# Mixture-of-experts layer in 27 tiles of 128 slots, each expert's weights split once and kept in DRAM as two fp16 parts

## The chip, the core and the metric

One NeuronCore of a Trainium2 chip runs one program. The metric is the device time of one execution in microseconds; the kernel before took 1913.81 us (median of 3 runs, 1913.32 to 1914.93). The core has a matrix engine (PE), a vector engine (DVE), an activation engine (ACT), a general engine (POOL, which here also issues DMAs and takes powers) and a sync engine (SP, which here only issues DMAs). Each runs its own list of instructions in order, and they wait for each other by semaphores.

## The reference

A graph layer on 1250 nodes (10 tiles of 128) with 1024 features and 20,000 edges, all in float32:

```python
xn = layernorm(x)
x  = x + graph_net(xn, src, dst) + linear_attention(xn)      # two SAGE layers; K = 2 key/value sets
h  = layernorm(x)
logits = h @ router_w.T + router_b
top2, idx = top_k(logits, 2);  w = softmax(top2)
out = 0
for e in range(8):                                           # 512 hidden features per expert
    cw  = sum(where(idx == e, w, 0))
    y   = gelu(h @ w1[e].T + b1[e]) @ w2[e].T + b2[e]
    out = out + y * cw
x  = x + layernorm(out + h) * ln_w + ln_b
```

## The kernel before

Every float32 matrix product is made of three fp16 ones: each operand is split into a high part (the value rounded to fp16) and a low part (the rest), and high·high, high·low and low·high are added in PSUM. ACT writes the high part of a weight block, DVE the low part. A block is 128 x 1024 float32 (512 KB); four pairs of blocks are one batch (`batch_load`, `convert`), and the two SBUF buffers called `stage` take the blocks from DRAM.

The stages follow each other on PE: keys and values, queries, `wo` (the output projection; on the side POOL scatters the edge table, 6 indirect DMAs called `place` per node tile), `z` and `s` (node features by two weight matrices, with the adjacency matrix built between), `a` (aggregation over the adjacency, 8 chunks, `a_chunk` on PE and `h_chunk` on ACT and DVE), `z1` (10 chunks), `f` (10 chunks, `f_body`, ends with the second layernorm and the router's logits). Two products that read the same node tile are 48 matmuls of 512 columns. PE, ACT and DVE walk the chunks of a stage in step; in each stage some weight batches for the next are loaded and split.

Then comes the routing: DVE ranks the (node, expert) pairs, and each expert gets its slots in a list, rounded up to whole groups of 256. There are 17 groups whatever the router says (2500 pairs in groups of 256, plus one for each of 8 experts). For each group, in `expert_group`: POOL gathers 2 x 128 rows of `y` by an indirect DMA (`gather`), PE turns them (16 transposes), ACT and DVE split them; PE makes the first product (96 matmuls of 256 columns, lines 1145 to 1147, weights standing still and the nodes moving), ACT takes the Gelu with `b1` as a column, ACT and DVE split it, PE makes the second product (48 matmuls of 512 columns, lines 1159 to 1161), DVE adds the bias and the router's weight (`yo`), and POOL adds the rows into `sums` by an indirect DMA (`add_rows`), one after the other.

The weights of a group's expert are loaded again for every group: 8 blocks in float32 (SP, `group_load`, line 459) through four staging buffers, each split by ACT (line 1405) and DVE (line 2060) into one half of `wslot` while the other half is in use. So the order of one group is: load of a block, high part, low part, and the buffer is free for the next load. After the last group the sums are loaded back, normalised and stored (`end_body`, `finish`).

Of the kernel before, what the change touches and what calls it, by code (L numbers as in the profile page):

```python
# [31 lines left out]
P = 128  # L32
# [26 lines left out]
MOE_GROUPS = TOP * N // (2 * P) + EXPERTS  # L59
MOE_TILES = 2 * MOE_GROUPS  # L60
# [16 lines left out]
def program(nc, x, edge_src, edge_dst, weights, rows, cols, b1col, router, router_b, b2, out):  # L77
    x_t = x.rearrange("(t p) d -> p t d", p=P)
    out_t = out.rearrange("(t p) d -> p t d", p=P)
    with ExitStack() as ctx:  # L80
# [8 lines left out]
        sum_d = sum_rows[0:NP, :].rearrange("(t p) d -> p t d", p=P)  # L89

# [11 lines left out]
        r1, r2 = region(4 * KC * NP), region(4 * KC * NP)  # L102
        r_adj = region(2 * T * NP)
# [18 lines left out]
        acc = put("acc", [P, T, D], F32, r2)  # L122
# [3 lines left out]
        stage = put("stage", [P, 2, D], F32, r_stage)  # L126

        ident = small("ident", [P, P])
        colv = small("colv", [P, 4, KC])
        b1c = small("b1c", [P, EXPERTS * 4])  # L130
# [38 lines left out]
        w = Work(r_adj, r_slot)  # L169
# [5 lines left out]
        w = Work(r2, r_adj)  # L175
# [22 lines left out]
        w = Work(r_adj, r_slot)  # L198
# [18 lines left out]
        w = Work(r_adj, r_slot)  # L217
# [29 lines left out]
        w = Work(r_adj, r_slot)  # L247
# [5 lines left out]
        mgroup = w("mgroup", [P, 2, MOE_GROUPS])  # L253
# [20 lines left out]
        w = Work(r1, r2)  # L274
        xg = w("xg", [P, 2, 2, D])
        xT_hi_t = w("xT_hi", [P, 2, KC, 2 * P], F16)
        xT_lo_t = w("xT_lo", [P, 2, KC, 2 * P], F16)
        gelu_hi = w("gelu_hi", [P, 4, 2 * P], F16)
        gelu_lo = w("gelu_lo", [P, 4, 2 * P], F16)
        g32 = w("g32", [P, 2, 2 * P])  # L280
        w = Work(r_adj, r_slot)
        yo = w("yo", [P, 2, 2, D])
        b2_bc = w("b2_bc", [P, 2, D])

        expert_i = w("expert_i", [P, MOE_GROUPS], I32)
# [8 lines left out]
        stage2 = w("stage2", [P, 2, D])  # L294
        b2_cw = w("b2_cw", [P, 2, D])

        x1in = put("x1in", [P, T, D], F32, r_slot + 2 * 4 * 4096)
        assert r_slot + 2 * 4 * 4096 + 4 * T * D <= r_stage + 2 * 4 * D
        w = Work(r1, r2)
        fin = w("fin", [P, 2, D])  # L300
# [7 lines left out]
        names = """x_in0 x_in1 x_in2 x_in3 first_in0 first_in1 first_in2 first_in3 ln0_nmr consts_in cols_in const_made rank_step minus_out edge_tot edge_placed  # L308
# [1868 lines left out]
```

## Time and profile before

| what | value |
|---|---|
| median of 3 runs | 1913.81 us |
| the profiled execution | 1911.63 us, its span 1910.1 us |
| PE busy | 1743.3 us, 91% of the span |
| DVE, ACT, POOL busy | 1076.3, 621.0, 492.3 us |
| moved by DMA | 227.73 MB, 119 GB/s over the span |

The profile's own execution is 2.18 us below the median. Busy PE time is modelled, since matmuls overlap: a matmul of 512 columns is listed at 0.38 us while the next starts 0.215 us later, so stages are read by starts and by waits. The rows of the section below are of this execution.

### The profile page before, as it was taken

What the parts mean: (1) busy time and instruction counts of PE and PEld (TensorE: products, weight loads), DVE (VectorE), ACT (ScalarE), POOL (GpSimd) and SP (SyncE); (2) the same over time, 40 slices, a digit from 0 to 9 for tenths busy, and PEclk for the clock granted to TensorE, in tenths of its full rate; (3) what the DMA queues carried; (4) which work ended last, traced back from release to release, by engine and by line L of the source; (5) the groups of instructions that cost most, each with busy time, mean ns of one, the idle gap of its engine ahead of it and who ended that gap; (6) DMA issues with size and microseconds to landing.
All of it is one profiled execution on the core that took longest, in us unless ns stands there. A gap on an engine that the chain in (4) does not pass through costs nothing.

```text
span 1910.1 us, 28693 instructions
## 1 busy us (share of the span) xinstructions
PE 1743.3 (91%) x10156; PEld 959.4 (50%) x10156; DVE 1076.3 (56%) x2066; ACT 621.0 (33%) x840; POOL 492.3 (26%) x438
## 2 busy tenths in 40 slices
PE   7999999999999999999999999999588988889860
PEld 3454444444555444555555444444365666556630
DVE  6666868755677334787643212333556566565628
ACT  4442323323355201333301110001145556555520
POOL 2212111278544476000000001232212222122212
PEclk9999999999999999999999999999889999999985
DMA  5210101202010243112221111243268877887774
GB/s 227 74 62 24 45 23 45 78 24 67 23 45 22 89 136 113 45 38 85 78 75 54 55 44 67 110 151 113 88 232 275 242 235 256 275 275 235 234 225 187
DMA packets 67472, 227.73 MB, mean 119 GB/s; under 512 B 12352, under 2 KB 12608, under 8 KB 67392
## 3 DMA queue, kind: packets, MB, share of 16 engines
q1 hardware_dynamic: 41040, 147.05, 21.3%
q0 software_dynamic: 26352, 79.63, 14.5%
q8 instruction: 49, 0.80, 0.2%
q14 instruction: 31, 0.25, 0.0%
HBM read 176.53 MB, written 50.11 MB: 119 GB/s over the span
## 4 chain that ended last, share of the span: by engine, by line
PE 64%; DMA 11%; DVE 9%; issue 7%; ACT 5%; POOL 3%; DVEq 0%; ACTq 0%; SPq 0%; POOLq 0%
PE ps L748 13%; PE ps L749 13%; PE ps L750 13%; DMA stage<-in_weights 7%; PE ps L996 4%; PE ps L758 2%; PE ps L1084 2%; PE ps L1085 2%; PE ps L975 2%; PE ps L980 2%; ACT wslot L1405 2%; DVE wslot L2060 2%; POOL bucket_rows L546 2%; PE ps L807 1%; PE ps L948 1%
## 5 line engine op out<-in xcount | busy, mean ns | idle before, releaser
L748 PE MATMUL ps<-wslot,act_hi 128*128 128x512 f16 x1280 | 486.9, 380 | 3.0 <-DVE act_lo L1497 1.5
L749 PE MATMUL ps<-wslot,act_hi 128*128 128x512 f16 x1280 | 486.4, 380 | 0.0
L750 PE MATMUL ps<-wslot,act_lo 128*128 128x512 f16 x1280 | 486.4, 380 | 0.0
L2060 DVE SCALAR_TENSOR_TENSOR wslot<-stage,wslot 128x1024 f16<-128x1024 f32 x128 | 153.5, 1223 | 137.3 <-ACT wslot L1405 137.1
L750 PEld LDWEIGHTS ps<-wslot,act_lo 128*128 128x128 f16 (+1 forms) x1280 | 125.5, 98 | 152.2 <-issue 1.9
L748 PEld LDWEIGHTS ps<-wslot,act_hi 128*128 128x128 f16 (+1 forms) x1280 | 125.5, 98 | 143.2 <-issue 4.5
L749 PEld LDWEIGHTS ps<-wslot,act_hi 128*128 128x128 f16 (+1 forms) x1280 | 125.5, 98 | 139.3 <-issue 1.4
L546 POOL DMA_INDIRECT bucket_rows<-pay,idx x157 | 168.6, 1074 | 49.9 <-issue 45.5
L1405 ACT ACTIVATE wslot<-stage 128x1024 f16<-128x1024 f32 x128 | 130.9, 1048 | 93.5 <-DMA stage<-in_weights 93.5
L1145 PE MATMUL ps<-xT_hi,wslot 128*128 128x256 f16 x544 | 152.0, 279 | 6.3 <-ACT g L1394 5.9
L1146 PE MATMUL ps<-xT_lo,wslot 128*128 128x256 f16 x544 | 151.6, 279 | 0.0
L1147 PE MATMUL ps<-xT_hi,wslot 128*128 128x256 f16 x544 | 151.3, 278 | 0.0
L713 POOL DMA_INDIRECT sums<-yo,sum_i x34 | 59.4, 1747 | 348.2 <-DVE yo L2071 251.6
L539 POOL TENSOR_TENSOR nrm<-ssq,half_pow 128x8 f32<-128x8 f32 x40 | 78.2, 1956 | 238.7 <-DVE ssq L1693 238.4
L1159 PE MATMUL ps<-wslot,gelu_hi 128*128 128x512 f16 x272 | 103.2, 379 | 4.3 <-DVE gelu_lo L2052 4.2
L1161 PE MATMUL ps<-wslot,gelu_lo 128*128 128x512 f16 x272 | 103.1, 379 | 0.0
L1160 PE MATMUL ps<-wslot,gelu_hi 128*128 128x512 f16 x272 | 103.1, 379 | 0.0
L1452 DVE SCALAR_TENSOR_TENSOR wslot<-stage,wslot 128x1024 f16<-128x1024 f32 (+1 forms) x80 | 94.3, 1219 | 11.9 <-ACT wslot L1185 11.8
L1185 ACT ACTIVATE wslot<-stage 128x1024 f32 (+1 forms) x80 | 80.0, 1045 | 58.3 <-DMA stage<-in_weights 58.3
L1252 ACT ACTIVATE k_hi<-kb 128x512 f16<-128x512 f32 x40 | 25.2, 630 | 180.2 <-DVE kb L1710 180.2
L996 PE MATMUL ps<-act_hi,wslot 128*128 128x512 f16 (+1 forms) x384 | 82.5, 339 | 0.0
L758 PE MATMUL ps<-ident,xg 128*128 128x128 f32 x272 | 40.6, 298 | 38.8 <-DVE xT_lo L2042 36.4
(308 smaller groups left out, 2885.3 us busy)
## 6 DMA issues: line engine op xcount, KB each, us to landing
stage<-in_weights SPq DMA_DIRECT2D x208, 512.0 KB, 5.2
b_bc<-in_b SPq DMA_DIRECT2D x17, 512.0 KB, 9.9
sums<-yb POOLq DMA_DIRECT2D x11, 512.0 KB, 4.7
xin<-in_x SPq DMA_DIRECT2D x10, 512.0 KB, 5.8
xin<-in_x POOLq DMA_DIRECT2D x10, 512.0 KB, 4.9
mixed<-mo POOLq DMA_DIRECT2D x10, 512.0 KB, 3.7
xm<-mixed POOLq DMA_DIRECT2D x10, 512.0 KB, 4.2
y<-yb POOLq DMA_DIRECT2D x10, 512.0 KB, 4.1
```

Of the source, the lines that this page charges most:

```text
L546: pool.indirect_dma_start(out=bucket_rows, out_offset=bass.IndirectOffsetOnAxis(ap=idx[:, n:n + 1].bitcast(U32), axis=0), in_=pay[:, n, :] ...
L748: pe.matmul(ps[:, b, :], lh, w_at(s, pos, 0, 0, 512), start=(pos == 0), stop=False)
L749: pe.matmul(ps[:, b, :], lh, w_at(s, pos, 1, 0, 512), start=False, stop=False)
L750: m = pe.matmul(ps[:, b, :], ll, w_at(s, pos, 0, 0, 512), start=False, stop=(pos == KC - 1))
L996: m = pe.matmul(ps[:, bank + n, 0:w_], lhs, rhs[:, k, c0:c0 + w_], start=(k == 0 and n_pass == 0), stop=(k == KC - 1 and n_pass == 2))
L1145: pe.matmul(o, w_at(slot, k, 0, f * P, P), rh, start=(k == 0), stop=False)
L1146: pe.matmul(o, w_at(slot, k, 0, f * P, P), rl, start=False, stop=False)
L1147: m = pe.matmul(o, w_at(slot, k, 1, f * P, P), rh, start=False, stop=(k == KC - 1))
L1159: pe.matmul(ps[:, 4 + b, :], gh, wh, start=(k == 0), stop=False)
L1160: pe.matmul(ps[:, 4 + b, :], gh, wl, start=False, stop=False)
L1405: act.activation(wslot[:, 8 * (1 - par) + 4 * j + f, 0, :], t, ACT.Copy, scale=SW)\
L2060: dve.scalar_tensor_tensor(at(1), t, SW, at(0), ALU.mult, ALU.subtract)\
```

## The change

- The list of slots is cut into 27 tiles of 128 (2500 pairs in tiles of 128, rounded down, plus 8), and each expert's slots are rounded up to 128.
- The expert weights are split once, before the routing: 32 steps (`prep`) of two blocks each, 5 in `wo`, 8 in `a`, 10 in `z1`, 9 in `f`. A step loads two blocks in float32 (1 MB), ACT and DVE write both parts, and SP stores them to `expert_w` in DRAM (1 MB). One pair of buffers serves a stage, so the steps of a stage follow each other: store, next load, ACT, DVE.
- An expert's 8 blocks come back as one DMA of 4 MB in fp16 (`expert_load`) into one of three places (`expert_slots`). Expert 0 is loaded when all steps are stored, 1 and 2 while the routing runs, the others when the last tile of the expert three before is done (`y_evac` against a table value). The conversions and loads per group are gone, and batch 10 of `convert` with them.
- In a tile the first product has the nodes standing still and the weights moving (24 matmuls of 512 columns); so its result has nodes as rows, DVE adds `b1` as a row, and PE turns the Gelu's output (4 transposes, `turn_gelu`). PE's order is first product of t, transposes of t+1, second product of t-1 (24 matmuls of 512), Gelu transposes of t. The place of a tile's expert is a register read from a table in SBUF (`tile_value`).
- The 27 tiles are written out, not looped. The SBUF regions are moved so that the three places fit; DVE computes three small tables more.

```diff
-MOE_GROUPS = TOP * N // (2 * P) + EXPERTS
-MOE_TILES = 2 * MOE_GROUPS
+MOE_TILES = TOP * N // P + EXPERTS
+SLOTS = 3
+WO_PREP, AGG_PREP, Z_PREP, PREPS = 0, T // 2, T // 2 + KC, 4 * EXPERTS
+F_PREP = Z_PREP + T
...
+            def prep_load(bufs, s):
+                for k in range(2):
+                    sp.dma_start(bufs[0][:, k, :], weights[8 * DENSE + 2 * s + k]).then_inc(S[f"block_io{k}"], 16)
+            def prep_store(bufs, s):
+                for k in range(2):
+                    sp.wait_ge(S["prep_lo"], 2 * s + k + 1)
+                    sp.dma_start(expert_w[2 * s + k], bufs[1][:, k].rearrange("p a d -> p (a d)"))\
+                        .then_inc(S[f"block_io{2 + k}"], 16)
...
+            sp.wait_ge(S["s_ready"], KC)
+            prep_load(agg_bufs, AGG_PREP)
+            for s in range(AGG_PREP, Z_PREP):
+                prep_store(agg_bufs, s)
+                if s + 1 < Z_PREP:
+                    prep_load(agg_bufs, s + 1)
...
+            def expert_load(e):
+                to = 8 * ((e + 1) % SLOTS)
+                sp.dma_start(expert_slots[:, to:to + 8].rearrange("p b h d -> p b (h d)"),
+                             expert_w[8 * e:8 * e + 8].rearrange("b p d -> p b d")).then_inc(S["ew_in"], 16)
...
+            for e in range(SLOTS, EXPERTS + 1):
+                done = sp.value_load(ends_i[0:1, e - SLOTS:e - SLOTS + 1], min_val=1, max_val=MOE_TILES)
+                sp.wait_ge(S["y_evac"], done)
+                if e < EXPERTS:
+                    expert_load(e)
+                    expert_made(e)
...
+            def prep(bufs, s):                      # ACT
+                for k in range(2):
+                    act.wait_ge(S[f"block_io{k}"], prep_full(s + 1))
+                    act.wait_ge(S[f"block_io{2 + k}"], prep_full(s))
+                    act.activation(bufs[1][:, k, 0, :], bufs[0][:, k, :], ACT.Copy, scale=SW).then_inc(S["prep_hi"], 1)
...
+            def prep(bufs, s):                      # DVE
+                for k in range(2):
+                    dve.wait_ge(S["prep_hi"], 2 * s + k + 1)
+                    dve.scalar_tensor_tensor(bufs[1][:, k, 1, :], bufs[0][:, k, :], SW, bufs[1][:, k, 0, :], ALU.mult,
+                                             ALU.subtract).then_inc(S["prep_lo"], 1)
...
+            chunk_loop(dve, z1_body)
+            for k in range(2):
+                dve.wait_ge(S[f"block_io{2 + k}"], prep_full(F_PREP))
...
+            for t in range(MOE_TILES):              # PE
+                first_product(t, at[t])
+                if t + 1 < MOE_TILES:
+                    turn(t + 1)
+                    at.append(tile_value(pe, tile_p, t + 1))
+                if t > 0:
+                    second_product(t - 1, at[t - 1])
+                turn_gelu(t)
+            second_product(MOE_TILES - 1, at[-1])
```

On PE, in the expert stage, before: the end of a group's first product, the eight transposes of the next group's second half, and the second product (`xg` are gathered rows, `wslot` weights).

```order
L1146 MATMUL ps<-xT_lo,wslot 128x256
L1147 MATMUL ps<-xT_hi,wslot 128x256
L758 MATMUL ps<-ident,xg 128x128 x8
L1159 MATMUL ps<-wslot,gelu_hi 128x512
L1160 MATMUL ps<-wslot,gelu_hi 128x512
L1161 MATMUL ps<-wslot,gelu_lo 128x512
```

And now, from the end of a tile's second product to the next tile's first (`g` is the Gelu's output, `tile_u` and `tile_p` the tables).

```order
L1235 ISA
L1235 MATMUL ps<-expert_slots,gelu_hi 128x512
L1236 MATMUL ps<-expert_slots,gelu_lo 128x512
L1245 MATMUL ps<-ident,g_168 128x128 x4
L403 TENSOR_LOAD tile_u
L403 ISA x2
L1220 ISA
L1220 MATMUL ps<-expert_slots,xT_hi 128x512
L1221 ISA
L1221 MATMUL ps<-expert_slots,xT_hi 128x512
L1222 MATMUL ps<-expert_slots,xT_lo 128x512
```

All products have 512 columns now, two register reads per tile stand in PE's list, and two of three matmuls have a register instruction ahead of them for the address.

On DVE, in the loop of stage `a` (`tg` and `s` are the scaled sum and the node features, `act_lo` the low part), before:

```order
L1880 TENSOR_TENSOR tg<-ps,dinv 128x1250
L1883 SCALAR_TENSOR_TENSOR s_132<-s_132,tg 128x1250
L1887 ISA
L1887 SCALAR_TENSOR_TENSOR act_lo<-s_132,act_hi 128x1250
L1879 REGISTER_ALU
L1880 TENSOR_TENSOR tg<-ps,dinv 128x1250
```

and now:

```order
L1974 TENSOR_TENSOR tg<-ps,dinv 128x1250
L1977 SCALAR_TENSOR_TENSOR s_134<-s_134,tg 128x1250
L1981 ISA
L1981 SCALAR_TENSOR_TENSOR act_lo<-s_134,act_hi 128x1250
L1541 ISA
L1542 SCALAR_TENSOR_TENSOR agg_prep_out<-agg_prep_in,agg_prep_out 128x1024
L1541 REGISTER_ALU
L1542 SCALAR_TENSOR_TENSOR agg_prep_out<-agg_prep_in,agg_prep_out 128x1024
```

Two low parts of a `prep` step stand behind each chunk, and the next chunk's `tg` stands behind them.

On SP, in stage `z1`, before: two blocks of a dense batch.

```order
L387 ISA
L387 DMA stage<-in_weights 128x1024
L386 REGISTER_ALU
L387 ISA
L387 DMA stage<-in_weights 128x1024
```

and now, from one chunk to the next, where a dense batch's blocks come in too:

```order
L477 DMA expert_w<-z_prep_out 128x2048 x2
L471 DMA z_prep_in<-in_weights 128x1024 x2
L413 DMA stage<-in_weights 128x1024 x2
L477 DMA expert_w<-z_prep_out 128x2048 x2
L471 DMA z_prep_in<-in_weights 128x1024 x2
```

Each pair of stores waits for DVE's low parts, and the loads of the next step and of the dense batch wait behind them on SP.

## Rows read from the trace of the kernel before

**Rows 1.** The page's head.

```profile
span 1910.1 us, 28693 instructions
```

**Rows 2.** Windows (a, z1, f, routing, experts): PE, PEld, DVE, ACT, POOL busy; PEclk, DMA, GB/s.

```profile
960.00:1052.00 92.00, 92.00 (x529) 51.76 (x528) 40.32 (x23) 10.02 (x8) 4.75 (x9) 1.00 0.18 63
1052.00:1156.00 104.00, 104.00 (x484) 47.18 (x482) 24.55 (x21) 18.02 (x18) 1.58 (x3) 1.00 0.16 56
1156.00:1361.00 205.00, 203.96 (x1168) 100.04 (x1166) 67.58 (x83) 17.79 (x18) 49.70 (x55) 1.00 0.28 105
1361.00:1400.00 39.00, 9.97 (x122) 8.44 (x119) 26.05 (x83) 5.85 (x6) 12.37 (x19) 0.61 0.43 153
1400.00:1844.00 444.00, 399.18 (x2701) 269.90 (x2699) 259.24 (x296) 249.28 (x330) 94.75 (x60) 0.98 0.80 254
```

**Rows 3.** Chain that ended last, two groups' steps: start us, us, what.

```profile
1598.44 8.41 DMA stage<-in_weights
...
1624.76 10.01 DMA stage<-in_weights
```

**Rows 4.** Timeline of PE, first and last expert matmul: start us, us, operation.

```profile
1400.61 0.42 PE L1145 MATMUL ps<-xT_hi,wslot 128*128 128x256 f16 x1
...
1843.21 0.38 PE L1161 MATMUL ps<-wslot,gelu_lo 128*128 128x512 f16 x1
```

**Rows 5.** Timeline of ACT, stage z1: two chunks' high parts.

```profile
1062.83 1.02 ACT L1353 ACTIVATE z_hi<-ps 128x1024 f16<-128x1024 f32 x1 [6.05 <-PE ps L750]
1073.19 1.02 ACT L1353 ACTIVATE z_hi<-ps 128x1024 f16<-128x1024 f32 x1 [9.34 <-PE ps L750]
```

**Rows 6.** Chain, stage f: eight float32 transposes on PE.

```profile
1185.31 0.87 PE ps L758 x8
```

**Rows 7.** Groups by line, expert stage: busy us, mean ns, idle before.

```profile
L2060 DVE SCALAR_TENSOR_TENSOR wslot<-stage,wslot 128x1024 f16<-128x1024 f32 x128 | 153.5, 1223 | 137.3 <-ACT wslot L1405 137.1
...
L1405 ACT ACTIVATE wslot<-stage 128x1024 f16<-128x1024 f32 x128 | 130.9, 1048 | 93.5 <-DMA stage<-in_weights 93.5
...
L2071 DVE SCALAR_TENSOR_TENSOR yo<-ps,cw_y,b_cw 128x512 f32<-128x512 f32 x68 | 46.2, 741 | 7.0 <-PE ps L1161 7.0
```

**Rows 8.** Instructions of line 1816, DVE's register reads: ns min/median/max.

```profile
L1816 DVEq TENSOR_LOAD <-block_i x128: 296/302/895, 766.5 to 942.5; - x128
```

**Rows 9.** Chain that ended last, behind the experts.

```profile
1851.13 5.86 DMA sums<-yo,sum_i
...
1857.40 4.34 DMA acc<-sums
```

**Rows 10.** Timeline of POOL, stage wo, while two stage blocks are loading.

```profile
667.31 0.96 POOL L546 DMA_INDIRECT bucket_rows<-pay,idx  x1 [0.30 <-issue]
669.94 1.44 POOL L546 DMA_INDIRECT bucket_rows<-pay,idx  x1 [1.68 <-DMA bucket_rows<-pay,idx]
```

**Rows 11.** Timeline of DVE, end of stage wo.

```profile
720.10 1.24 DVE L1788 TENSOR_TENSOR mo<-mo,xin 128x1024 f32<-128x1024 f32 x1 [1.11 <-DMA xin<-in_x]
721.26 2.35 DVE L1452 SCALAR_TENSOR_TENSOR wslot<-stage,wslot 128x1024 f32 x2
```

**Rows 12.** Who waited for whom on PE: total us, times, longest.

```profile
PE ps L748 <- DVE wslot L1452: 0.5, 1, 0.5
```

**Rows 13.** Timeline of DVE, stage a, one chunk.

```profile
1020.69 1.46 DVE L1880 TENSOR_TENSOR tg<-ps,dinv 128x1250 f32<-128x1250 f32 x1 [4.56 <-PE ps L980]
...
1025.34 1.46 DVE L1887 SCALAR_TENSOR_TENSOR act_lo<-s,act_hi 128x1250 f32 x1 [1.59 <-ACT act_hi L1343]
1031.26 1.46 DVE L1880 TENSOR_TENSOR tg<-ps,dinv 128x1250 f32<-128x1250 f32 x1 [4.45 <-PE ps L980]
```

**Rows 14.** DMA issues: KB each, median us to landing.

```profile
sums<-yb POOLq DMA_DIRECT2D x11, 512.0 KB, 4.7
...
x1in<-x SPq DMA_DIRECT2D x1, 5120.0 KB, 19.0
...
s<-selfT POOLq DMA_DIRECT2D x8, 625.0 KB, 4.1
```

More of the change, by code:

```diff
@@ new lines, in _ @@
+            prep_store(wo_bufs, 4)
+            for i in range(1, 4):
+                pair_load(7, i)
+            batch_load(8)
+            pair_load(9, 0)
+            sp.wait_ge(S["s_ready"], KC)
[4 more added lines that the diff above has]
+                    prep_load(agg_bufs, s + 1)
+            sp.wait_ge(S["h_lo"], KC)
+            sp.wait_ge(S["dcol_ready"], 1)
@@ new lines, in add_rows @@
+            def add_rows(t):
+                pool.wait_ge(S["y_evac"], t + 1)
+                if t > 0:
+                    pool.wait_ge(S[f"yo_out{1 - t % 2}"], 16 * ((t + 1) // 2))
+                pool.indirect_dma_start(
+                    out=sum_rows, out_offset=bass.IndirectOffsetOnAxis(ap=sum_i[:, t:t + 1].bitcast(U32), axis=0),
+                    in_=yo[:, t % 2, :], in_offset=None, compute_op=ALU.add).then_inc(S[f"yo_out{t % 2}"], 16)
+            for t in range(4):
+                gather(t)
@@ L725, in _ @@
+            for t in range(MOE_TILES):
+                if t + 4 < MOE_TILES:
+                    gather(t + 4)
+                add_rows(t)
             pool.wait_ge(S["bias_in"], 16 * 2)
@@ L1165, in _, with turn, block_of, first_product @@
-            turn(0, 0, 0, 0)
-            turn(0, 0, 1, 0, bank=6)
-            group_loop(pe, expert_group)
+            def turn(t):
+                pe.wait_ge(S[f"xg_in{t % 4}"], 16 * (t // 4 + 1))
+                if t > 0:
+                    pe.wait_ge(S["xT_lo"], t)
+                transposes(1, xg[:, t % 4, :]).then_inc(S["x_T"], 1)
+            def block_of(at, k, part, c0):
+                return expert_slots[:, ds(8 * at + k, 1), part, c0:c0 + 512].rearrange("p a d -> p (a d)")
+            def first_product(t, at):
+                pe.wait_ge(S["w_made"], tile_value(pe, tile_u, t))
+                pe.wait_ge(S["xT_lo"], t + 1)
+                if t > 0:
+                    pe.wait_ge(S["g_biased"], t)
+                for k in range(KC):
+                    xh, xl = xT_hi_t[:, t % 2, k, :], xT_lo_t[:, t % 2, k, :]
+                    wh, wl = (block_of(at, k // 2, part, (k % 2) * 512) for part in (0, 1))
+                    pe.matmul(ps[:, 0, :], xh, wh, start=(k == 0), stop=False)
+                    pe.matmul(ps[:, 0, :], xh, wl, start=False, stop=False)
+                    m = pe.matmul(ps[:, 0, :], xl, wh, start=False, stop=(k == KC - 1))
+                m.then_inc(S["g_ready"], 1)
@@ new lines, in turn_gelu @@
+            def turn_gelu(t):
+                pe.wait_ge(S["g_gelu"], t + 1)
+                if t > 0:
+                    pe.wait_ge(S["g_lo"], t)
+                for k in range(4):
+                    m = pe.matmul(ps[:, 5, k * P:(k + 1) * P], g32[:, t % 2, k * P:(k + 1) * P], ident[:],
+                                  start=True, stop=True, is_transpose=True)
+                m.then_inc(S["g_T"], 1)
+            turn(0)
+            pe.wait_ge(S["experts_made"], 1)
+            at = [tile_value(pe, tile_p, 0)]
@@ L1843, in z_body @@
             def z_body(c, j, conv):
+                if c == 0:
+                    for k in range(2):
+                        dve.wait_ge(S[f"block_io{2 + k}"], prep_full(AGG_PREP))
                 if c < Z_FIRST:
@@ L2081, in _ @@
+            turned(0)
+            dve.wait_ge(S["experts_made"], 1)
+            for t in range(MOE_TILES):
+                expert_tile(t)
+            weighted(MOE_TILES - 1)
             dve.wait_ge(S["x_in2"], 48)
```

420 lines of the change are left out of this document (201 added, 219 removed).

## The prediction, made before the changed kernel ran

> **What bounds the kernel now.** I read the windows by stage first, then the chain that ended last, then PE's timeline at both ends of the expert stage, and last the engines' timelines in the stages into which the change puts work. The reader is to see two different kernels in one. From `a` to `f` PE is busy almost without a gap (92.00 of 92 us in `a`, 104.00 of 104 in `z1`, 203.96 of 205 in `f`) at the full clock, while DMA is used at 0.16 to 0.28 there [rows 2]. In the expert stage PE is busy 399 of 444 us and DMA at 0.80 [rows 2], and the chain passes in each group through a weight load of 8 to 10 us; two groups' loads start 26.3 us apart [rows 3]. So the experts are bound by loading and splitting weights, with PE not far behind, and the stages ahead of them by PE alone. A wait put into those stages is paid in full; transfers there are free only as long as nothing waits for them.
>
> **The experts on PE.** First expert matmul 1400.61, last 1843.21: 442.6 us for 17 groups [rows 4]. Afterwards no block is split here, so PE's own work should set the pace. In `z1` a chunk of 48 matmuls of 512 columns takes 1073.19 - 1062.83 = 10.36 us, 0.216 each [rows 5]; eight float32 transposes take 0.87, 0.109 each [rows 6]. A tile has 24 + 24 matmuls of 512 columns and 8 + 4 transposes: 10.36 + 1.31 = 11.67 us, and 27 tiles 315. At the ends: the first tile has nothing between its product and the Gelu (0.8) and begins at the low clock (the routing's window has 0.61 [rows 2]; about 1.4), the last one's Gelu parts have no cover (1.7), and it has no next tile to turn (-0.87): 318.
>
> What should be hidden in a tile: DVE's bias row and low part of the Gelu (512 columns, 0.74 each), `yo` (1024 columns, 1.48) and `xT_lo` (1024 columns like a block's low part, 1.22), 4.2 us by [rows 7], and about as much on ACT. Each has a product of 5.2 us between its input and the matmul that needs it: the transposes of t+1 stand ahead of the second product of t-1, and the Gelu of t behind it. POOL has one gather and one add per tile, against two of each per group now. Expert loads: the 5 MB of `x1in` landed in 19.0 us, 276 GB/s [rows 14], so 4 MB want 15.2 us, against some 3.4 tiles or 39 us per expert, and a place comes free two experts early.
>
> New on PE's own queue are two register reads per tile. No row shows one on PE. On DVE one takes 0.302 us [rows 8], with the register instructions behind it about 0.5, so 54 of them cost between 0 (issued while queued matmuls run) and 27 us. I take 8, nearer to hidden, since each stands behind transposes that can still be running. The address instructions ahead of two matmuls in three I cost at nothing, between 0 and 5; they would stand under 0.216 us of matmul.
>
> The Trainium skill's page "DMA: Bandwidth & Descriptors" (Latency and other measured facts) gives a register load from SBUF a floor of about 600 ns; the row on DVE is half of that, so here the measurement decides. By the page's figure, all exposed, the term would be an estimated 32 us. Against that, "TensorE: Matmul & The Clock Gate" (Architectural detail) gives PE a queue of 64, by which most of it would be covered; no row here shows PE's queue around such a read.
>
> So the stage takes 318 + 8 = 326 us, a gain of 117 (between 97 and 125).
>
> **Routing and end.** DVE's added table instructions come behind the gathers' issue, and the first gather is waited for anyway; loads of experts 1 and 2 now share the DMA with that gather. 0, between -3 and +4. At the end: today the last two adds follow one another, and from the last matmul to the last landing (1851.13 + 5.86 = 1856.99) pass 13.8 us [rows 4, 9]. Then only one add is left: matmul 0.38, `yo` 1.48, issue 0.6, landing 5.9, together 8.3. Gain 5.5. What follows is unchanged.
>
> **The price in `wo`.** PE starts `z` when the last dense block is split: DVE's pair at 721.26 [rows 11], for which PE waits 0.5 us [rows 12]. That pair waits for `xin` [rows 11], which POOL issues between its scatters, so POOL's delay is PE's delay. While two blocks (1 MB) load, one scatter waits 1.68 us for an earlier one [rows 10]. The change sends 2 MB more after chunks 1, 3, 5 and 7, so bursts of 3 MB instead of 1. I take 1.5 to 2 us for each of the first three, and 3 for the fourth, which meets the last `xin`: 8 us. Bounds: 0, if the scatters pass between the blocks, and 20, if each of 10 MB costs 2 us. DVE's and ACT's own work (2 x 1.22 and 2 x 1.05 us, [rows 7]) lies in their idle time here.
>
> **The price in `a`, `z1` and the start of `f`.** 18 steps follow each other through one pair of buffers per stage, and DVE and ACT walk in order, so a late step holds the next chunk's evacuation. I work out a step's cycle, from the end of one second low part to the next. A block of `sums` sent right behind one of `y` lands after 4.7 us [rows 14]; at 276 GB/s a block takes 1.9 us, so two cost 3.8 and some 1.4 are latency (with half a us between the two issues). Four transfers (two stores, the first sent 1.2 us ahead, and two loads): 1.4 + 7.6 - 1.2 = 7.8; then ACT 1.05, DVE 1.22 [rows 7], hops 0.4: 10.5 to 10.7 us. In `z1` a chunk is 10.36; three of the ten steps have 1 MB of dense weights more, which mostly falls into the 2.5 us in which the DMA waits for ACT and DVE: +1 each. In `a` a chunk is 1031.26 - 1020.69 = 10.57 [rows 13], and 625 KB of `s` per chunk share the DMA: 11.5, or 12.8 if nothing overlaps.
>
> The chain: chunk 4 of `a` reaches DVE at 1020.69, chunk 0 therefore near 978; `tg` to the end of `act_lo` takes 6.1 [rows 13], the two low parts 2.45: first step done at 987. 17 cycles more: 7 x 11.5 + 10 x 10.7 + 3 = 190.5, so 1177.5; stores landed 4.3 later, DVE's wait for them ahead of `f` ends, and its first add 1.2 later: 1183. PE wants that add for the second chunk of `f`, 1156 + 20.5 = 1176.5 [rows 2]. Late by 6.5. With 12.8 and 11.6 as cycles it is late by 25. I take 12. Inside `a` and `z1` PE works on two chunks' slack, so a slip shows only where it adds up, at `h_lo` between the stages and at `f`. Bounds: 0, and, if four transfers took 4.7 each one after another, a cycle of 20: 154. In `f` a chunk has 20.5 us, twice a cycle: 0, between 0 and 5; and the 4 MB of expert 0 lie under the routing.
>
> **The sum.** -117 - 5.5 + 8 + 12 = -102.5, on the profiled execution of 1911.63 (span 1910.1 [rows 1]): 1809.1; the median lay 2.2 above it: 1811.
>
> **Rivals.**
> - *Everything added is hidden.* For it: DMA shares of 0.16 to 0.28 in these stages, and a cycle that is a chunk's length. Against it: POOL's scatters in `wo` already wait. Register reads 0, early stages 3: -125 - 5.5 + 3 = -127.5, 1786.
> - *Register reads are exposed on PE and the slow cycles hold.* -98 - 5.5 + 8 + 25 = -70.5, 1843. For it: PE has never had such a read here.
> - *The ring doesn't run ahead*, so the change doesn't do what it says: each expert's 15.2 us stand in PE's path, 8 x 15.2 = 122 against the gain and the 20 us ahead of it: 1933. Against it: a place is free for two experts' tiles before its load is needed.
> - *Slower, by the step chain alone:* the expert stage gains 122, and from 18 us per cycle on (987 + 17 x 18 + 5.5 - 1176.5 = 122) the chain through DVE in `a` and `z1` takes it all back. At 20 us: -122.5 + 154 + 8 = +39.5, 1953. For it: one buffer pair, so store, load and both splits never overlap. Against it: it needs transfers of 4.7 us that do not overlap, while the pair of `y` and `sums` does.
>
> **Chances.** My forecast 0.63, all hidden 0.15, exposed reads with slow cycles 0.14, ring 0.04, chain 0.04. The last two are slower; all others are faster by far more than 0.2% (3.8 us, about what a measurement of this kernel can tell from no change). So faster 0.93, same 0.01, slower 0.06. The range from 1782 to 1858 covers the first three with the unknown terms' nearer bounds (wo 20, cycles up to 13.5); some 0.15 lies outside, most above.
>
> **What would show it.** In the profile after: PE's spacing between first products of neighbouring tiles (11.7, with reads up to 12.7); no wait of PE on DMA in the experts; the start of `z` later by POOL's delay; DVE's idle time in `a` and `z1` ending on ACT's high parts that wait for `prep_in`, and its wait on `expert_w` ahead of `f`. I am wrong if tiles take over 13 us, or if `f` begins its second chunk over 40 us late.

## The result, and the profile after

The changed kernel took 1801.82 us (median of 4 runs, 1798.67 to 1804.13) against 1914.37 for the kernel before (1913.32 to 1916.48): a ratio of 0.941, 95% interval 0.939 to 0.943. The forecast was 1811, with a range from 1782 to 1858. Its profiled execution took 1802.07 us, with a span of 1800.6 against 1910.1 [rows 1]: 109.5 us less, where the sum said 102.5.

The windows of the changed kernel answer to [rows 2]; `wo`, of which [rows 10 to 12] speak, stands first (columns: window, its length, busy time of PE, PEld, DVE, ACT, POOL, granted clock of PE, DMA share, GB/s):

```profile
646.00:734.00 88.00, 75.55 (x344) 33.29 (x343) 38.89 (x33) 14.79 (x14) 61.18 (x58) 0.98 0.65 223
...
970.00:1062.00 92.00, 92.00 (x521) 51.33 (x520) 54.99 (x36) 23.84 (x22) 4.75 (x9) 0.98 0.61 211
1062.00:1168.00 106.00, 106.00 (x497) 48.38 (x495) 50.03 (x43) 39.13 (x39) 1.58 (x3) 1.00 0.71 253
1168.00:1374.00 206.00, 204.95 (x1173) 100.47 (x1170) 81.53 (x95) 31.36 (x30) 51.16 (x55) 1.00 0.58 205
1374.00:1413.00 39.00, 7.75 (x107) 6.53 (x104) 24.09 (x89) 4.79 (x5) 11.00 (x18) 0.53 0.81 306
1413.00:1733.00 320.00, 314.31 (x1588) 161.78 (x1588) 100.65 (x107) 84.83 (x108) 61.66 (x48) 0.98 0.64 189
```

The work moved as the diff says: in `a`, `z1` and `f` the DMA share went from 0.16 to 0.28 up to 0.58 to 0.71, and PE stayed busy there throughout. The expert stage is now PE's (314 of 320 us). What is worse is the first row: from 646 to 734 us, in `wo`, PE was busy for 75.55 of 88 us; in the kernel before the same stretch has 87.54.

The two ends of the expert stage on PE's timeline (answers to [rows 4]), with the start at the low clock, 0.43 us from matmul to matmul:

```profile
1414.57 0.61 PE L1220 MATMUL ps<-expert_slots,xT_hi 128*128 x1 [2.59 <-DVE xT_lo L2150]
1414.96 0.63 PE L1221 MATMUL ps<-expert_slots,xT_hi 128*128 x1
...
1738.79 0.38 PE L1236 MATMUL ps<-expert_slots,gelu_lo 128*128 x1
```

And DVE's evacuation of two neighbouring tiles, which gives the length of a tile (its idle time ends on PE's product each time):

```profile
1709.31 1.28 DVE L2159 SCALAR_TENSOR_TENSOR yo<-ps,cw_y,b_cw 128x1024 f32<-128x1024 f32 x1 [2.90 <-PE ps L1236]
1720.98 1.28 DVE L2159 SCALAR_TENSOR_TENSOR yo<-ps,cw_y,b_cw 128x1024 f32<-128x1024 f32 x1 [2.90 <-PE ps L1236]
```

A tile is 11.67 us, to the hundredth what 48 matmuls and 12 transposes come to. The stage is 1738.79 - 1414.57 = 324.2 us instead of 442.6.

What PE waited for in the changed kernel (us in total, times, longest), at the first tile and in the `wo` loop:

```profile
PE ps L835 <- DMA xg<-y,node_i: 6.8, 1, 6.8
PE ps L825 <- DVE mo L1872: 6.3, 4, 2.2
...
PE ps L825 <- DVE wslot L1534: 6.2, 1, 6.2
```

The last two together are 12.5 us, 6.3 in four waits inside the `wo` loop and 6.2 in one at the start of `z`; before, there was one of 0.5 [rows 12].

From stage to stage, by the starts and ends of PE's matmuls, before and after:

| stretch | before | after | difference |
|---|---|---|---|
| start to first matmul of `s` | 837.8 | 849.0 | +11.2 |
| `s`, `a`, `z1`, `f` | 522.1 | 523.9 | +1.8 |
| routing, to the first expert matmul | 40.7 | 41.7 | +1.0 |
| experts, first to last matmul | 442.6 | 324.2 | -118.4 |
| from there to the end of the span | 66.9 | 61.8 | -5.1 |

They add up to the 109.5.

### The profile page after: what moved, and what is told of

Its sections match the earlier page's. It is cut to its first block, busy times and chain, and to the rows that moved or that the text cites. A ratio compares the mean times of both kernels' runs of the same rounds, so it can differ in the third digit from the quotient of the medians.

```text
span 1800.6 us, 26158 instructions
## 1 busy us (share of the span) xinstructions
PE 1662.5 (92%) x9056; PEld 849.3 (47%) x9056; DVE 982.4 (55%) x1940; ACT 514.4 (29%) x671; POOL 464.1 (26%) x424
## 3 DMA queue, kind: packets, MB, share of 16 engines
q0 software_dynamic: 24336, 72.29, 13.8%
## 4 chain that ended last, share of the span: by engine, by line
PE 78%; DVE 7%; DMA 7%; issue 3%; POOL 3%; ACT 2%; DVEq 0%; SPq 0%; ACTq 0%; POOLq 0%
PE ps L825 14%; PE ps L826 14%; PE ps L827 14%; PE ps L1073 5%; PE ps L1220 3%; PE ps L1221 2%; PE ps L1222 2%; PE ps L835 2%; PE ps L1057 2%; PE ps L1162 2%; PE ps L1161 2%; PE ps L1052 2%; PE ps L1236 2%; PE ps L1234 2%; PE ps L1235 2%
## 5 line engine op out<-in xcount | busy, mean ns | idle before, releaser
L792 POOL DMA_INDIRECT sums<-yo,sum_i x27 | 42.9, 1589 | 258.8 <-DVE yo L2159 232.5
L1534 DVE SCALAR_TENSOR_TENSOR wslot<-stage,wslot 128x1024 f16<-128x1024 f32 (+1 forms) x72 | 84.8, 1219 | 12.0 <-ACT wslot L1278 11.8
L1220 PE MATMUL ps<-expert_slots,xT_hi 128*128 x216 | 83.7, 387 | 4.2 <-DVE xT_lo L2150 2.9
L1221 PE MATMUL ps<-expert_slots,xT_hi 128*128 x216 | 83.8, 388 | 0.0
L1222 PE MATMUL ps<-expert_slots,xT_lo 128*128 x216 | 83.6, 387 | 0.0
L1234 PE MATMUL ps<-expert_slots,gelu_hi 128*128 x216 | 81.9, 379 | 1.6 <-DVE gelu_lo L2175 1.6
L1235 PE MATMUL ps<-expert_slots,gelu_hi 128*128 x216 | 81.9, 379 | 0.0
L1236 PE MATMUL ps<-expert_slots,gelu_lo 128*128 x216 | 81.9, 379 | 0.0
L2167 DVE SCALAR_TENSOR_TENSOR g_in<-ps,b1s 128x512 f32<-128x512 f32 x27 | 18.7, 691 | 112.1 <-PE ps L1222 112.1
L2159 DVE SCALAR_TENSOR_TENSOR yo<-ps,cw_y,b_cw 128x1024 f32<-128x1024 f32 x27 | 34.7, 1284 | 82.5 <-PE ps L1236 82.5
L1487 ACT ACTIVATE xT_hi<-ps 128x1024 f16<-128x1024 f32 x27 | 27.6, 1023 | 173.7 <-PE ps L835 173.7
L1278 ACT ACTIVATE wslot<-stage 128x1024 f32 (+1 forms) x72 | 72.0, 1045 | 17.4 <-DMA stage<-in_weights 17.4
```

Source lines behind the costliest of these rows:

```text
L1220: pe.matmul(ps[:, 0, :], xh, wh, start=(k == 0), stop=False)
L1221: pe.matmul(ps[:, 0, :], xh, wl, start=False, stop=False)
L1222: m = pe.matmul(ps[:, 0, :], xl, wh, start=False, stop=(k == KC - 1))
L1234: pe.matmul(ps[:, 3 + hh, :], gh, wh, start=(k == 0), stop=False)
L1235: pe.matmul(ps[:, 3 + hh, :], gh, wl, start=False, stop=False)
L1236: m = pe.matmul(ps[:, 3 + hh, :], gl, wh, start=False, stop=(k == 3))
```

## The experiments

Ratios are to the kernel before, run beside each. The base, the changed kernel once more, stood beside the runs of the scatters, the first gather and the fillers. Where another run is set against it, its 1801.03 us is carried over; the kernel before took 1914.90 us beside the base, and 1913.79 and 1912.80 beside the others.

**The base.** 

> The changed kernel as it is, as the base of the three runs beside it. Expected: 1802 us again (1798 to 1805), with the wo loop 3 to 14 us longer than in the kernel before and an expert tile every 11.67 us.

1801.03 us (1799.34 to 1802.26), ratio 0.9407 (0.9392 to 0.9421). Its stretch from `s` to the end of `f` is 522.1 us, exactly that of before, so the +1.8 of the table is no price of the change. Its expert stage is 321.1 us, 3 less than in the first profile: what one execution shows there is known to some 3 us.

**Where the `wo` loop lost its time.**

```diff
-Q_PLACED = 2 * (T + 3)
-WO_PLACED = 6 * T
+Q_PLACED = 4 * (T + 3)
+WO_PLACED = 3 * T
```

> Four instead of two of POOL's edge scatters behind each q step, and so three instead of six behind each wo chunk; nothing else. Theory A (the wo loop lost its time to POOL's scatters: the new 512 KB transfers make each one land after 6 to 8.3 us where it took less, four may be open, so six in a chunk take 9 to 12 us against the 10.36 us that PE needs for one, and the x rows and the stores of the chunk wait behind them): the five PE waits at the start of z (6.3 and 6.2 us) shrink to under 2 us each in sum under 4, the time falls by 8 to 13 us, to 1789 to 1794. Theory B (the loss is DVE's own: the added subtractions of the prepared blocks push its evacuations back): no change, 1799 to 1805, and the waits stay. Theory C (the scatters are as dear in the q steps): the q loop grows by as much as the wo loop gains, 1799 to 1805.

1784.75 us (1782.23 to 1789.65), ratio 0.9325 (0.9307 to 0.9344): 16 us less than the base, more than theory A said; part of it is the low clock behind the waits (in the base 9 matmuls, 1.9 us). The first is a window of the run, the second all that PE waited for from 640 to 860 us:

```profile
646.00:734.00 88.00, 88.00 (x410) 39.89 (x408) 46.01 (x42) 17.34 (x17) 52.02 (x53) 1.00 0.76 275
```

```profile
PE ps L1025 <- DVE dst_1h L1902: 0.9, 1, 0.9
```

PE is busy for 88 of 88 us although DMA carries more per us than in the changed kernel (0.76 against 0.65). How the price came about shows on POOL's own timeline in the changed kernel, one chunk of `wo`, from the store of one chunk's `mo` to the next:

```profile
669.90 0.58 POOL L678 DMA_DIRECT2D mixed<-mo  x1
670.47 0.58 POOL L682 DMA_DIRECT2D xin<-in_x  x1
671.35 1.01 POOL L628 DMA_INDIRECT bucket_rows<-pay,idx  x1 [0.30 <-issue]
672.67 1.00 POOL L628 DMA_INDIRECT bucket_rows<-pay,idx  x1 [0.30 <-issue]
673.98 0.96 POOL L628 DMA_INDIRECT bucket_rows<-pay,idx  x1 [0.30 <-issue]
675.45 0.96 POOL L628 DMA_INDIRECT bucket_rows<-pay,idx  x1 [0.51 <-DMA bucket_rows<-pay,idx]
679.90 1.06 POOL L628 DMA_INDIRECT bucket_rows<-pay,idx  x1 [3.50 <-DMA bucket_rows<-pay,idx]
681.27 1.96 POOL L628 DMA_INDIRECT bucket_rows<-pay,idx  x1 [0.30 <-issue]
683.24 0.58 POOL L678 DMA_DIRECT2D mixed<-mo  x1
```

One store, one load, six scatters and two waits (0.51 and 3.50) are 13.3 us here; the six periods from 659.21 to 733.04 are 12.3 on the mean, where the kernel before has 10.4 (661.97 to 724.57) and PE needs 10.36. POOL had become the slowest engine of the loop, its delay grew from chunk to chunk, and the last dense block waited behind it. DVE's timeline at the end of the loop shows how:

```profile
726.33 1.22 DVE L1872 SCALAR_TENSOR_TENSOR mo<-ps,bsum 128x1024 f32<-128x1024 f32 x1 [7.42 <-DMA mixed<-mo]
728.71 1.23 DVE L1877 TENSOR_TENSOR mo<-mo,xin 128x1024 f32<-128x1024 f32 x1 [1.16 <-DMA xin<-in_x]
729.85 2.35 DVE L1534 SCALAR_TENSOR_TENSOR wslot<-stage,wslot 128x1024 f32 x2
```

DVE waits 7.42 us for the store of an earlier `mo` and then 1.16 for `xin`. POOL issues both, and the last pair of dense blocks stands behind them; PE's wait of 6.2 us ends with that pair. With three scatters a chunk POOL catches up and waits for DVE's `mo` in the last chunks (stores at 694.79 to 725.67, 10.3 us a chunk). The four scatters cost nothing in the `q` steps: `s` starts at 836.8 us, 15.0 earlier than in the base. Theory B and C fall.

**Without the preparing in `wo`.** The ten block loads, conversions and stores of that loop are gone, the six scatters a chunk are back:

```diff
-WO_PREP, AGG_PREP, Z_PREP, PREPS = 0, T // 2, T // 2 + KC, 4 * EXPERTS
+AGG_PREP, Z_PREP, PREPS = 0, KC, 4 * EXPERTS - T // 2
...
-            prep_load(wo_bufs, WO_PREP)
...
-                             expert_w[8 * e:8 * e + 8].rearrange("b p d -> p b d")).then_inc(S["ew_in"], 16)
+                             expert_w[8 * (e % 6):8 * (e % 6) + 8].rearrange("b p d -> p b d")).then_inc(S["ew_in"], 16)
```

> The five preparing steps of the wo loop (ten blocks: loads, conversions, stores) are left out, and experts 6 and 7 are loaded from the blocks of experts 0 and 1 in their place, so the last two experts' weights are not theirs; loads, tiles and instructions of the expert stage are the same. POOL's six scatters a chunk stay. Theory A (the scatters are slow only beside the new transfers): the wo loop is as short as with the scatters moved away, the PE waits at the start of z go, 1784 to 1788. Theory B (six scatters behind a chunk are dear by themselves, or by where the buffers lie now): the loop stays, 1797 to 1803.

1783.77 us, ratio 0.9313 (0.9286 to 0.9341); `s` starts at 836.6 us. So either side of the collision, POOL's scatters or the added blocks, can be taken away with the same gain: six scatters a chunk are affordable alone, the added blocks are affordable alone, and the price is in having both in one loop. Theory A stands.

**The register reads.** Eight more in each tile behind the transposes of the next tile's rows:

```diff
                     at.append(tile_value(pe, tile_p, t + 1))
+                    for _ in range(8):
+                        tile_value(pe, tile_p, t + 1)
```

> Eight more register reads (of the same place number) on PE in each of 26 tiles, behind the transposes of the next tile's rows; their values are not used. Theory A (the reads run ahead on PE's sequencer while the matmuls that it has queued run: the two of each tile cost 0 where the prediction counted 8 us): a tile stays at 11.67 us, 1800 to 1803. Theory B (each read holds PE up by its 302 ns): 26 times 8 times 0.302 = 63 us, 1864. Theory C (hidden in part: as far as the queue lasts): something between, with a tile of 12 to 13.5 us.

1949.72 us, ratio 1.0174 (1.0137 to 1.0212): 148 us over the base, more than twice theory B. A tile takes 17.86 us (1502.35 to 1520.21 on PE). The first block is the timeline of PE around the reads of one tile, the second the register loads of the reading line on PE's sequencer from 1495 to 1520 us, and the last six of them alone (count, ns min/median/max, first and last start):

```profile
1507.97 1.04 PE L835 MATMUL ps<-ident,xg 128*128 128x128 f32 x8
1513.34 0.50 PE L1234 MATMUL ps<-expert_slots,gelu_hi 128*128 x1 [4.33 <-issue]
1513.63 0.63 PE L1235 MATMUL ps<-expert_slots,gelu_hi 128*128 x1
```

```profile
L403 PEldq TENSOR_LOAD <-tile_p x9: 298/301/1011, 1505.8 to 1512.5; - x9
...
L403 PEldq TENSOR_LOAD <-tile_p x6: 298/301/307, 1509.2 to 1512.5; - x6
```

Most loads show 0.30 us, but the last six start 3.3 / 5 = 0.66 us apart: what follows each on the sequencer counts as well. Two of the first three took longer, the longest 1.01 us, for a reason that the rows don't give. So the nine reads fill the 7.2 us from 1505.8 to 1513.0. The first starts 3.2 us before the transposes ahead of it end (1509.0); 7.2 - 3.2 = 4.0 is nearly all of the hole of 4.33. Behind the hole some nine matmuls take 3.6 us (1513.34 to 1516.97) instead of 1.9. 4.3 + 1.7 is nearly all of the 6.2 by which the tile grew. Theory C had the mechanism and not the size: a read costs some 0.66 us of the sequencer, is free as long as the sequencer's lead over the array lasts, and past that costs its own length and a low clock. The two reads of a tile in the changed kernel lie within the lead. The Trainium skill's page "DMA: Bandwidth & Descriptors" (Latency and other measured facts) puts a floor of about 600 ns on a `tensor_load`; by the rows the load itself takes 0.30, and only the spacing of whole reads, 0.66, is near that figure.

**The chain of preparing steps.** 1 MB more behind each step's stores in `z1`:

```diff
                 prep_store(z_bufs, Z_PREP + c)
+                sp.dma_start(copies[2 * c:2 * c + 2], weights[2 * c:2 * c + 2]).then_inc(S["bsum_in"], 16)
```

> Behind the two stores of each of the ten preparing steps of the second z loop the same queue also copies 1 MB of weights within DRAM, to a tensor that nobody reads; the step's next load stands behind it. Theory A (the chain of load, two conversions and store was free because its round, 9.4 us in the trace, is shorter than a chunk's 10.36 us on PE; the prediction had it at 10.6): the round grows by 3 us (1 MB at the 356 GB/s that 253 GB/s at 0.71 share mean) to 6 us (if a copy counts as a read and a write), that is to 12.4 to 15.4 us, and nine rounds put 18 to 45 us on the loop, 1820 to 1847. Theory B (the chain is hidden beside PE whatever its length, since PE waits only for the evacuations): 0 to 3 us, 1800 to 1806.

1816.91 us (1810.31 to 1822.12), ratio 0.948 (0.9449 to 0.951): 14 us over the base, outside both, nearer to A. SP's issues give the round, the first and the last store of `z1`, and the second list what PE waited for from 1060 to 1400 us (`x1b` is the first add of `f`):

```profile
1089.94 1.57 SPq L478 DMA_DIRECT2D expert_w<-z_prep_out  x2
...
1201.75 1.58 SPq L478 DMA_DIRECT2D expert_w<-z_prep_out  x2
```

```profile
PE ps L828 <- DVE x1b L2017: 5.3, 1, 5.3
PE ps L828 <- DVE wslot L1537: 4.1, 1, 4.1
PE ps L828 <- DVE z_lo L1998: 3.6, 2, 2.7
PE ps L828 <- issue: 1.1, 3, 0.4
```

Nine rounds in 111.81 us are 12.4 each, 2.06 over a chunk, 18.6 in all. PE waited 14.1 (1.0 in the base's `z1` and `f`), and behind the waits some 19 matmuls stand 0.43 us apart, 4.1 us more. The stretch from the start of `s` to the end of `f` is 18 to 20 us longer than in other profiles, so nearly the whole of 18.6 was paid, and this execution (1822.12) is the slowest of the four. So the mechanism is as the prediction had it: a round longer than a chunk is paid in each of the nine. Where exactly the free part ends, between rounds of 9.8 us (the changed kernel's mean in `z1`) and 12.4, is not shown.

**The ring.** Two places instead of three:

```diff
+PLACES = 2
...
-            expert_load(2)
-            expert_made(2)
...
-            for e in range(SLOTS, EXPERTS + 1):
+            for e in range(PLACES, EXPERTS + 1):
...
```

> A ring of two places instead of three: expert e is loaded when the last tile of expert e-2 is done, not e-3. From the times of the expert loads in the trace of the changed kernel, the experts have 3, 1, 7, 2, 1, 3, 4 tiles, and the last 6. A load with its bias rows takes 22.4 us to land. Theory A (the ring's run-ahead hides the loads, and only just): expert 2 (behind the one-tile expert 1) waits about 21 us, expert 4 about 10, expert 5 (behind the one-tile expert 4) about 21, the others nothing; in sum 45 to 60 us, 1847 to 1862. Theory B (a load of 4 MB is hidden in any case, PE being the bound): under 5 us, 1800 to 1807.

1862.72 us, ratio 0.9735 (0.9708 to 0.9762), 62 us over the base. All waits of PE for a load in that run:

```profile
PE ps L1218 <- SPq L534: 55.8, 4, 20.9
```

Theory A's 52 (21 + 10 + 21) came as 55.8 (in order 20.6, 12.9, 20.9 and 1.4), and behind the first of them the matmuls stand 0.43 us apart again. Two places would have given back over half of the gain. With three, one load came late, by 1.3 us:

```profile
PE ps L1220 <- SPq L533: 1.3, 1, 1.3
```

**What the loads and what the fewer tiles were worth.** The kernel before without the loads and conversions behind the first group:

```diff
                 e = sp.value_load(expert_i[0:1, ds(g + 1, 1)], min_val=0, max_val=EXPERTS - 1)
-                for i in range(4):
-                    for j in range(2):
...
-                pe.wait_ge(S["w_lo"], 8 * g + 8 * (DENSE + 1))
+                pe.wait_ge(S["w_lo"], 8 * (DENSE + 1))
...
```

> The kernel before, with the loads and the conversions of groups 1 to 16 left out: every group multiplies with the weights that lie in its half of the slots (those of expert 0, or of the last dense matrix), the 17 groups of two tiles, the gathers and the scatters stay. It splits the 118 us that the expert stage gained. Theory A (loads bounded the groups: PE was busy for 398.6 of the 443 us of that stage): the stage is then PE's own 17 times some 22.6 us, 385 to 398, and the time falls by 45 to 57 us, to 1857 to 1869; the rest of the 118, 61 to 73 us, comes from the seven tiles fewer. Theory B (the loads were hidden beside PE and what ended the waits was the chain of evacuations): under 10 us, 1904 to 1914, and all the gain is of the fewer tiles and the other order.

1851.45 us, ratio 0.9666 (0.9636 to 0.9696), 61 us less. The stage is 1402.3 to 1784.8, 382.5 us, without a wait of PE in it but for 2.8 at its start. So 60 of the 118 us were loads and conversions; this run doesn't part the two. The other 58 (382.5 to 324.2) are all the rest of the change together: seven tiles fewer, at 382.5 / 34 = 11.25 us some 79, less what a tile costs more now (27 times 11.67 - 11.25, some 11) and what the ends of the stage cost (9.1, below). Theory A, with a gain somewhat above its 45 to 57.

**The law of tiles.**

```diff
-MOE_TILES = TOP * N // P + EXPERTS
+MOE_TILES = 23
```

> The changed kernel with 23 tiles in place of 27: for the nodes of this input the eight experts fill 3, 1, 7, 2, 1, 3, 4 and 2 tiles, so the last four hold spare rows alone (27 is what any routing may need). Theory A (a tile costs its 11.67 us on PE and nothing else counts): -46.7 us, 1753 to 1756. Theory B (the last tiles also hide work that is then late: the 5 MB load of x1, 19 us, and the scatters): -30 to -42 us, 1759 to 1771, with a wait ahead of the end stage.

1752.39 us, ratio 0.9151 (0.9123 to 0.918), 49 us under the base: 12 us a tile. Theory A; nothing hid behind the last four tiles, which hold no node of this input.

**Two passes.** The pass with the rows' low part is left out (the same edit in the second product):

```diff
-                    pe.matmul(ps[:, 0, :], xh, wl, start=False, stop=False)
-                    m = pe.matmul(ps[:, 0, :], xl, wh, start=False, stop=(k == KC - 1))
+                    m = pe.matmul(ps[:, 0, :], xh, wl, start=False, stop=(k == KC - 1))
```

> The third product of each pair (the low part of the rows times the high part of the weights) is left out in both expert products: 16 of 48 matmuls of a tile, so the result lacks that part. Theory A (PE is the bound of the stage, and the loads come next): a tile is 16 times 0.2155 = 3.45 us shorter, 27 of them 93 us; but experts that follow a one-tile expert are then late, since a load with its rows takes 22.4 us: 7 to 9 us each for experts 2 and 5, so -74 to -90 us, 1711 to 1727. Theory B (the chain of transposes, copies, gelu and evacuations bounds a tile as well): less than 50 us, above 1750.

1727.76 us, ratio 0.9031 (0.9002 to 0.906): 73 us less, short of theory A's 74 to 90. One load was late, by 8.4 us, not two. What came next had been in neither theory; two steps of the run's chain:

```profile
1514.52 7.96 DMA sums<-yo,sum_i
...
1523.27 10.98 DMA sums<-yo,sum_i
```

Each add of a tile's rows is issued when the one before has landed, after 6 to 11 us beside the experts' loads, and a tile would take 8.2. PE itself waits for none of these adds in this run (its waits are the load's 8.4 and 2.6 for a gather), but they fall behind, and the stretch from the last matmul to the end is 66.2 us where the base has 61.0. At 11.67 us a tile this chain is hidden; that it would be the next bound is argued from these figures and not shown.

**The first gather.**

```diff
             sp.wait_ge(S["f_g"], T)
+            sp.wait_ge(S["x_T"], 1)
             expert_load(1)
             expert_made(1)
-            sp.wait_ge(S["x_T"], 1)
             expert_load(2)
```

> Expert 1's 4 MB load is started behind the turn of the first gathered tile, where before it started 8.5 us ahead of the gather. Theory A (the gather of the first tile landed after 9.9 us instead of 6.5 because that load shares the transfer engines): the gather lands after 6.5 us again, PE's wait on it falls from 6.8 to about 3.4, the time falls by 3 us, to about 1799; experts 1 and 2 then land about 43 us behind that point, expert 2 is wanted after 4 tiles (about 50 us), so no wait comes in. Theory B (the loads run just ahead and no more): expert 2 is late and PE waits up to 10 us at tile 4, 1805 to 1812.

1798.52 us (1796.84 to 1800.13), ratio 0.9395 (0.938 to 0.9409): 2.5 us under the base by the medians, with intervals that overlap. The chain of the run shows the gather beside no load:

```profile
1402.12 4.33 DMA xg<-y,node_i
```

In the changed kernel the same step is

```profile
1400.07 9.90 DMA xg<-y,node_i
```

So it is shown that the load slows the gather; the gain of the whole is not told apart from none. Expert 2 was not late.

**PE kept busy in the routing stage.**

```diff
+            def fill(n):
+
+                for _ in range(n):
+                    pe.matmul(ps[:, 0, :], z_hi[:, 0, 0:P], z_hi[:, 0, 0:512], start=True, stop=True)
...
+            fill(14)
             turn(0)
```

> 46 matmuls of 128x512 whose result nobody reads are put into PE's pauses of the routing stage (8, 18, 6 and 14 of them, ahead of the four waits); at 0.43 us each, the spacing at the low clock, every lot is as long as the pause or shorter. Theory A (the first expert tiles lose 4 to 5 us because the granted clock, which fell to 0.5 in the pauses at 1380 us, was still 0.5 for 13 of the first and 8 of the second tile's matmuls, 0.43 instead of 0.215 us apart): with PE busy in the pauses the granted clock is 1.0 when the first expert matmul starts, the time falls by 4 to 6 us, to 1796 to 1798. Theory B (the low clock of the start has another reason than the pauses, the full DMA engines for one): the clock stays 0.5 there and the time stays 1799 to 1805.

1796.69 us (1795.51 to 1802.98), ratio 0.9396 (0.9377 to 0.9415): 4.3 us less by the medians, again with overlapping intervals. Windows of this run, and then of the base, before and at the first expert matmul, and in the second tile:

```profile
1396.00:1410.00 14.00, 8.78 (x89) 4.67 (x88) 9.74 (x35) 0.35 (x1) 4.00 (x5) 0.88 1.01 398
1410.00:1416.00 6.00, 3.80 (x18) 1.86 (x19) 1.22 (x1) 0.67 (x1) 0.82 (x1) 1.00 1.03 393
...
1420.00:1425.00 5.00, 4.61 (x15) 2.02 (x16) 1.52 (x2) 1.61 (x3) 0.00 (x0) 0.66 1.01 408
```

```profile
1396.00:1410.00 14.00, 1.96 (x60) 1.76 (x60) 9.85 (x35) 0.00 (x0) 3.88 (x4) 0.50 1.00 391
1410.00:1416.00 6.00, 2.40 (x10) 1.81 (x11) 1.23 (x1) 1.02 (x1) 0.94 (x1) 0.50 0.74 260
...
1420.00:1425.00 5.00, 3.40 (x20) 1.91 (x18) 1.11 (x2) 1.47 (x3) 0.00 (x0) 1.00 1.02 414
```

The clock is 1.00 at the start, with DMA fuller than in the base, so theory B falls: the pauses bring the low clock. That ending them gains what theory A said is not shown. The first expert matmul comes 37.6 us behind the end of `f` instead of 41.7, but the eight transposes ahead of it explain only 1.1 of that (0.89 us instead of 1.98); in this execution the first gather landed after 7.26 us and in the base after 9.85. The stage itself is no shorter (321.1 in both): the base's profile has only some 8 matmuls at the low clock at its start, and this run has as many in the second tile (granted clock 0.66 from 1420 to 1425 us, 1.00 in the base). Theory A had priced the low clock from the first profile of the changed kernel, which has 22.

**All three together.** The edits of the scatters, the later load and the fillers (8 in the last lot).

> The three edits that took time out of the changed kernel, in one: four scatters a q step and three a wo chunk, expert 1's load behind the first turn, and the fillers (8, 18, 6 and, since the gather lands sooner now, 8). By the single runs, against 1801.0 for the changed kernel in their call: -16.3, -2.5 and -4.3. Theory A (three separate places, so the gains add): -20 to -23, 1778 to 1781. Theory B (the last two share one pause, the wait for the first gather: it is 6.8 us, and 4.7 of it were covered by fillers): -17.5 to -20, 1781 to 1784.

1782.12 us (1776.55 to 1783.47), ratio 0.9313 (0.929 to 0.9336), so by the ratios 18 us under the changed kernel, as theory B said; it beats both kernels. Against the scatters alone (0.9325) it is not told apart by time, though the first expert matmul comes 5.4 us sooner (1394.3 against 1399.7).

## Why the prediction was right, and where not

- **The sum.** Forecast and measured parts differ by +3.2 ahead of `s` (8 against 11.2), -10.2 from `s` to `f` (12 against 1.8), +1.0 in the routing, -1.4 in the experts and +0.4 at the end, together the 7 us by which the kernel was faster than the sum. Most of the miss is one term, the chain of preparing steps.
- **The bound.** Right: loads and conversions held the groups (60 us, shown by leaving them out), and PE sets the pace now. That the gain of 117 came as 118.4 is luck in part, for two terms in it were off and cancelled. Register reads: 8 forecast, 0 measured. The ends of the stage: 3 forecast, 324.2 - 27 x 11.67 = 9.1 measured (6.0 in the base's execution). In it are some 22 matmuls at 0.43 instead of 0.215 us (1414.57 to 1420.45 and 1427.18 to 1430.81: 2.9 + 1.7 us, where 1.4 was taken), the late load of 1.3, and PE's waits in the first and last tile's Gelu (1.7 and 1.6). The low clock is what varies: 1.6 us of it in the base.
- **The price in `wo`.** Mechanism right (POOL's scatters hold `xin`, `xin` holds the last dense block, that holds PE), but for the store of `mo`, which POOL issues just ahead of `xin` and for which DVE waits longer. Size too small: 8 forecast, 12.5 us of waits against 0.5, and 13 matmuls at the low clock behind the last one (2.7 us). That is more than the 11.2 of the table, because the stages ahead of `wo` happened to be shorter in that execution (the last matmul of keys and values starts at 482.6 us instead of 485.1). `s` came 15 us sooner when either side was taken away. The prediction priced each burst by itself and did not add up what POOL issues in a chunk. That sum was to be had from POOL's timeline in the kernel before, where a chunk without a wait takes 683.57 - 673.76 = 9.81 us:

```profile
673.76 0.58 POOL L596 DMA_DIRECT2D mixed<-mo  x1
...
683.57 0.58 POOL L596 DMA_DIRECT2D mixed<-mo  x1
```

  POOL's own issues leave so little of 10.36 us that a wait of 2 us already makes it the slowest engine, and then every chunk adds.
- **The chain in `a` and `z1`.** This term was mis-sized: 12 forecast, 0 measured. The round was put at 10.5 to 10.7 us from the 276 GB/s of one large load [rows 14]; that this rate was too low, because it holds that load's latency, is argued and not shown. In the trace the second conversions of a step's pair on ACT, two steps apart, give the round:

```profile
1093.39 1.06 ACT L1287 ACTIVATE z_prep_out<-z_prep_in 128x1024 f16<-128x1024 f32 x1 [0.17 <-DMA z_prep_in<-in_weights]
...
1112.36 1.06 ACT L1287 ACTIVATE z_prep_out<-z_prep_in 128x1024 f16<-128x1024 f32 x1 [0.19 <-DMA z_prep_in<-in_weights]
```

  18.97 us for two, 9.5 each, under a chunk's 10.36. The stores of the first and the last step of `z1`, and the add ahead of `f`:

```profile
1085.18 1.58 SPq L477 DMA_DIRECT2D expert_w<-z_prep_out  x2
...
1173.61 1.58 SPq L477 DMA_DIRECT2D expert_w<-z_prep_out  x2
```

```profile
1179.51 1.22 DVE L2014 SCALAR_TENSOR_TENSOR x1b<-ps,xm 128x1024 f32<-128x1024 f32 x1 [4.68 <-DMA expert_w<-z_prep_out]
```

  Nine rounds took 88.4 us, dense weights and waits for PE's chunks included, where the prediction counts 9 x 10.7 + 3 = 99. DVE's wait for the stores ahead of `f` is there as forecast, but PE had no wait for it: all its waits from 1060 to 1374 us are 1.1 us in three. With 1 MB more a step, at 12.4 us a round, the chain cost 14 us.
- **Routing and end.** 0 forecast, +1.0; -5.5 forecast, -4.7 from the last matmul to the last sums' landing (13.8 to 9.1). The last add (landing 6.13 us after its issue at 1741.75) was held up, because the one before had taken 7.47.
- **The rivals.** "All hidden" was right on the chain and the reads and wrong on `wo`; without the collision there the kernel took 1784 to 1785 us, where this rival has 1786. "Reads exposed" is wrong with two reads a tile and right for most of the eight added behind them. "The ring doesn't run ahead" is wrong with three places (1.3 us late) and partly right with two (55.8).
- **Slips in the working.** For a cycle of 20 us the chain's own formula, 987 + 17 x 20 + 5.5 - 1176.5, gives 156 and not 154. The two rivals called slower have 0.08 together, where "slower" was given 0.06. Neither bears on the forecast.

## What to carry to other kernels

When an engine issues small transfers in a loop that sits at the pace of another engine, add up its issues and its waits per round before giving the loop more traffic: it need not be on the critical path to become it. Find the round from which a chain of transfers costs, here the length of a chunk: a round of 9.8 us was free, and one of 12.4 was paid in each of nine. Price that round, where a trace has them, from transfers that overlap as its own will. A ring's depth is set by the shortest user (an expert of one tile), not by the mean.

## What was not expected of the hardware

- A register read on PE takes some 0.66 us of its sequencer, of which the load is 0.30, and is free only within a lead that was 3.2 us here, some 18 matmuls and transposes.
- Behind many pauses of PE some 7 to 14 matmuls followed at 0.43 us from one to the next, that is at 1.2 GHz: in `wo`, at the experts' start, behind late loads and behind the extra reads. Such a wait cost 1.3 to 2.9 us more than its length. It varies from one execution to the next: behind the same wait in the first tile the changed kernel's profile has some 9 and the base's none.
- Bias rows of 512 KB issued 1 us behind a 4 MB load in the same queue landed after 22.4 us, 5.4 us after that load (18.0 from its issue at 1557.45):

```profile
1558.50 22.43 DMA b2s<-in_b
```

  That, and not the 18.0 us of the load itself, is what the third place has to cover.
